# The two halves of a batch, put through an attention kernel in separate PSUM banks and interleaved on every engine

## The chip, the cores and the metric

The kernel runs on one core of a Trainium2 chip, as one program with one instruction list for each engine. The metric is the device time of one execution, in microseconds (us). The kernel before takes 324.29 us, the median of three executions (323.27, 324.29 and 326.67).

## What is computed

The input `x` has 16 sequences of 256 steps with 64 channels. The reference, cut to what matters:

```python
# 1. one transformer layer over 130 tokens: 129 spectrum bins and the last step
amp = jnp.abs(jnp.fft.rfft(x, axis=1))
src = jnp.concatenate([x[:, -1:, :], amp], axis=1) + pos_encoding
src = layer_norm(src + mha(src, l_in, l_out), ln1_g, ln1_b)          # 8 heads of 8
src = layer_norm(src + relu(src @ ff_w1.T + ff_b1) @ ff_w2.T + ff_b2, ln2_g, ln2_b)
out = mha(src, m_in, m_out)                                          # only the last token is used
tau = jnp.clip(softplus(out[:, -1:, :]) / 10.0, 0.01, 1.0)
# 2. a window mean of 32 steps, weighted by powers of tau: 225 positions
powers = tau[:, 0, :, None] ** seq
h = jnp.einsum('bdk,blkd->bld', powers / powers.sum(-1, keepdims=True), xw)
# 3. linear attention, 4 heads of 32: softmax of the keys over positions
context = jnp.einsum('bhld,bhle->bhde', k, v)
h = h + jnp.einsum('bhde,bhld->bhle', context, q) @ W_out + b_out   # q, k, v of layernorm(h)
# 4. 8 experts of 128, the two best of each position
gate_scores = n @ Wg + bg                                            # n = layernorm(h)
mask = jax.nn.one_hot(jax.lax.top_k(gate_scores, 2)[1], 8).sum(axis=-2)
y = gelu(einsum('td,edh->teh', n, W1) + b1) @ W2 + b2
out = h + einsum('ted,te->td', y, mask)
```

## The kernel before

The 16 sequences are 8 pairs (two sequences share the 128 partitions), and four pairs are a half: `h` is 0 or 1. A quad `c` is two pairs, `b` is a sequence, and `u` counts 32 pieces of attention scores, 16 in each half.

Every engine has its own list of steps, written out by hand, with a function for each step (`scores(u)`, `feed_step(h, cl, q)`, `choose(h)`, ...), and the same name stands for a step's part on each engine. The lists meet in semaphores: a step waits until a counter has reached a number, and adds one to its own at its end. An engine takes its list strictly in order, so whatever stands behind a waiting instruction waits with it. The order is thus set by the lists, and by the eight PSUM banks: a matmul that writes a bank has to wait until the bank's last result was read.

A half goes through these steps. The line numbers are those of the kernel before.

- Spectrum (L1167), amplitude, query and key projections (L1185, L1197).
- `scores` (L1242, TensorE), whose row maxima VectorE takes (L687). The maxima are transposed and added to the queries (VectorE, and GpSimd L327), so that the softmax is shifted.
- `shifted_scores` (L1289), ScalarE's exponential `weights` (L435), `weighted` (L1309, L1311), VectorE's `divide`.
- `attention_out` (L1324), then a layer norm: `centred` (L1330, ScalarE's squares L443), `variance` (L1337, ScalarE's square root L449, VectorE's reciprocal L781), `normalised` (L1344, VectorE's product L789, and ScalarE's addition of the bias L455). `feed_step` is the feed-forward in two layers (L1360, ScalarE's relu L463, L1364), and a second norm of the same steps follows.
- The chain of tau, for the last token alone: `tau_query` (L1371), `tau_keys`, `tau_scores` (L1388, ScalarE's exponential L474), `tau_context`, `tau_values`, `tau_out` (L1408, ScalarE's exponential and logarithm L480, L482). VectorE then makes the window's weights and scans the window, and ScalarE writes `hT`.
- Second attention: a norm (L1428, L1439), `key_projection` (L1448), `key_max` (VectorE L911) and exponential (ScalarE L515), transposes, `gram` (L1475), `context` (L1482, VectorE L937), `queries_in` (L1492), `mix` (L1498, VectorE L944), `residual` (L1507, L1509, VectorE L956).
- A norm, `norm2_transposed` (L1523), `gates` (L1535), VectorE's choice of the two experts (`choose`, 16 instructions from L999), `mask_rows` (L1547, copied by ScalarE L551 or by VectorE L1017).
- For each tile `t` of one pair (0 to 3 are half 0): eight `up_step` (L1562, L1563), a gelu each (ScalarE L560), four `down_step` (L1573, with the experts' second bias in L1577), VectorE's fold (L1024), `back` (L1590), VectorE's addition (L1031) and SyncE's store.

In the lists before, half 1's scores run interleaved with half 0's shifted scores, one sequence ahead (`AHEAD = 1`):

```python
            for b in range(2 * HALF):
                n = 2 * HALF + AHEAD + b
                shifted_scores(b)
                if n < B:
                    scores(2 * n)
                if b >= 2:
                    weighted(b // 2 - 1, b % 2)
                if n < B:
                    scores(2 * n + 1)
```

The `elif h` branch of `scores(u)` lets a piece of half 1 start only when the maximum of the piece before it has been taken, since all of them write banks 0 and 1 (`score_bank`). VectorE's `weight_scales` is 13 small instructions (L749 to L761) on the experts' weights.

## Time and profile before

| | |
|---|---|
| median of three executions | 324.29 us |
| the profiled execution | 326.67 us |
| its span on the core | 324.9 us |
| TensorE busy | 259.9 us (80%) |
| ScalarE, VectorE, GpSimd busy | 147.6, 143.2, 37.3 us |
| mean granted TensorE clock | 0.858 |
| chain that ended last | TensorE 68%, VectorE 16%, ScalarE 11% |

The profiled execution is the slowest of the three, and 1.77 us of it lie around its span. "Busy" is the time in which the engine has an instruction in work, and a matmul under a lower clock is busy for longer. The granted clock is the share of full speed that the chip gave TensorE. The chain that ended last is followed from the last instruction back, each time to what released it, so its shares say on whom the end waited.

### The profile page before, as it was taken

How to read it: one execution, taken by the hardware profiler on the slowest of the kernel's cores; microseconds unless marked ns; L12 is line 12 of the kernel's file. 1: busy time of each engine (PE TensorE's matmuls, PEld its weight loads, DVE VectorE, ACT ScalarE, POOL GpSimd, SP SyncE). 2: the span in 40 equal slices, each digit the busy share in tenths (PEclk: the TensorE clock that was granted, in tenths of full speed). 3: DMA queues.
4: the chain of work that ended last, by engine and by line, in shares of the span. 5: the costliest groups of instructions: out<-in, count | busy, mean ns of one | idle time of the engine just before them, and what ended most of it. 6: DMA issues, size and time to landing. Idle time of an engine off the chain costs nothing.

```text
span 324.9 us, 5804 instructions
## 1 busy us (share of the span) xinstructions
PE 259.9 (80%) x2408; PEld 170.2 (52%) x2408; DVE 143.2 (44%) x341; ACT 147.6 (45%) x267; POOL 37.3 (11%) x70
## 2 busy tenths in 40 slices
PE   2987977888898985779186877957785998999994
PEld 2755756767675662456063667836672243333332
DVE  3344652255435136224755583576394184111111
ACT  1456522131348224453546341556028963666640
POOL 6003223000500000007800000030000000000000
PEclk9997895599999998589657777896876998999999
DMA  8540000000000000000000000000000000000001
GB/s 220 181 169 2 2 3 0 2 3 4 3 2 2 2 0 0 2 0 0 1 0 2 0 1 2 0 0 0 2 1 0 2 14 16 0 16 14 16 14 28
DMA packets 8777, 5.91 MB, mean 18 GB/s; under 512 B 8112, under 2 KB 8112, under 8 KB 8624
## 3 DMA queue, kind: packets, MB, share of 16 engines
q1 hardware_dynamic: 8320, 3.77, 4.2%
q10 hardware_dynamic: 432, 1.79, 1.6%
q8 instruction: 19, 0.31, 0.4%
q14 instruction: 6, 0.05, 0.1%
HBM read 4.63 MB, written 0.92 MB: 17 GB/s over the span
## 4 chain that ended last, share of the span: by engine, by line
PE 68%; DVE 16%; ACT 11%; issue 3%; DMA 1%; SPq 0%; DVEq 0%; ACTq 0%
PE psum L1573 9%; PE psum L1242 5%; PE psum L1562 5%; PE psum L1309 5%; PE psum L1563 4%; PE psum L1289 3%; PE psum L1360 3%; PE psum L1167 2%; PE psum L1448 2%; PE psum L1590 2%; PE psum L1364 2%; PE psum L1428 2%; DVE mbuf L687 2%; PE psum L1185 2%; PE psum L1311 2%
## 5 line engine op out<-in xcount | busy, mean ns | idle before, releaser
L560 ACT ACTIVATE early<-psum,pk_att,scale 128x450 f32<-128x450 f32 x64 | 42.9, 723 | 20.7 <-PE psum L1563 20.6
L687 DVE TENSOR_REDUCE mbuf<-psum 128x4 f32<-128x520 f32 x32 | 21.7, 696 | 26.5 <-PE psum L1242 26.5
L435 ACT ACTIVATE arena<-psum 128x1040 f32<-128x1040 f32 x16 | 16.6, 1036 | 34.2 <-PE psum L1289 34.2
L1573 PE MATMUL psum<-early,pk_ffn 128*32 128x450 f32 x256 | 30.9, 565 | 0.0
L1562 PE MATMUL psum<-arena,amp 128*128 128x450 f16 x64 | 24.7, 387 | 5.1 <-ACT early L560 3.7
L1242 PE MATMUL psum<-arena 32*128 32x130 f32 x256 | 23.5, 348 | 5.8 <-DVE mbuf L687 4.6
L1563 PE MATMUL psum<-arena,amp 128*128 128x450 f16 x64 | 24.4, 382 | 0.0
L1242 PEld LDWEIGHTS psum<-arena 32*128 32x128 f32 x256 | 18.4, 229 | 11.0 <-issue 9.1
L1024 DVE COPY arena<-psum 128x450 f32<-128x450 f32 x8 | 5.0, 627 | 41.1 <-PE psum L1577 41.1
L1562 PEld LDWEIGHTS psum<-arena,amp 128*128 128x128 f16 x64 | 6.5, 102 | 29.2 <-ACT early L560 21.4
L1289 PE MATMUL psum<-arena 32*128 32x130 f32 x256 | 17.8, 327 | 1.0 <-ACT arena L435 1.0
L1309 PE MATMUL psum<-arena 128*32 128x130 f32 x512 | 18.4, 286 | 0.0
L1289 PEld LDWEIGHTS psum<-arena 32*128 32x128 f32 x256 | 14.5, 219 | 3.0 <-issue 1.9
L463 ACT ACTIVATE arena<-psum,pk_enc 128x260 f32<-128x260 f32 x16 | 7.6, 476 | 18.3 <-PE psum L1360 18.3
L1309 PEld LDWEIGHTS psum<-arena 128*32 128x32 f32 x512 | 13.7, 113 | 3.0 <-issue 1.4
L1167 PE MATMUL psum<-pk_dft,arena 128*128 128x256 f32 x32 | 10.0, 474 | 5.9 <-DMA arena<-x_dram 5.9
L327 POOL TENSOR_TENSOR arena<-arena,mT 128x260 f32<-128x260 f32 x14 | 9.6, 717 | 39.7 <-DVE mT L698 39.7
L1360 PE MATMUL psum<-early,pk_enc 128*128 128x260 f32 x32 | 11.7, 462 | 1.6 <-ACT early L455 0.9
L728 DVE RECIPROCAL rden<-psum 128x130 f32<-128x130 f32 x8 | 7.7, 965 | 10.1 <-PE psum L1311 10.1
L515 ACT ACTIVATE arena<-psum,km 128x225 f32<-128x225 f32 x16 | 7.0, 445 | 11.3 <-DVE km L911 11.3
L1364 PE MATMUL psum<-arena,pk_enc 128*128 128x260 f32 x32 | 10.9, 425 | 1.2 <-ACT arena L463 0.8
L1167 PEld LDWEIGHTS psum<-pk_dft,arena 128*128 128x128 f32 x32 | 7.5, 244 | 7.6 <-issue 6.2
(245 smaller groups left out, 493.1 us busy)
## 6 DMA issues: line engine op xcount, KB each, us to landing
pk_enc<-pack_enc_dram SPq DMA_DIRECT2D x1, 1061.5 KB, 7.4
arena<-x_dram SPq DMA_DIRECT2D x4, 256.0 KB, 4.3
out_dram<-arena SPq DMA_DIRECT2D x16, 56.0 KB
pk_ffn<-pack_ffn_dram ACTq DMA_DIRECT2D x1, 768.0 KB, 5.5
pk_qkv<-pack_qkv_dram SPq DMA_DIRECT2D x1, 690.0 KB, 5.7
pk_att<-pack_att_dram ACTq DMA_DIRECT2D x1, 658.0 KB, 4.0
pk_dft<-pack_dft_dram ACTq DMA_DIRECT2D x1, 320.0 KB, 3.3
out_dram<-arena SPq DMA_DIRECT2D x8, 0.5 KB
```

What stands on the lines that cost most here:

```text
L435: nc.scalar.activation(ET[:, b % 4, :, :, :].rearrange("p i g n -> p i (g n)"), psum[:, S_BANK:S_BANK + TILES, 0:GR * TOK], ACT.Exp, scale ...
L560: nc.scalar.activation(hid[:, t % 2, e, :], bank[up_bank(t, e)][:, 0:2 * LOUT], ACT.Gelu, bias=col["eb1"][:, e:e + 1], scale=inv_up).then_ ...
L687: nc.vector.tensor_reduce(mbuf[:, b // (2 * HALF), :].rearrange("p (i r) -> p i r", r=32)[:, two, at:at + GR], psum[:, k:k + 2, 0:GR * TOK ...
L1167: last = mm(bank[c][:, L * jj:L * jj + L], xl[:, t, P * j:P * j + P], dft[:, t, :], start=t == 0, stop=t == 1)
L1242: last = mm(bank[k + e][:, TOK * g:TOK * g + TOK], Qs[h][32 * i:32 * i + 32, n, g, 0:P], Ks[h][32 * i:32 * i + 32, n, g, :], start=True, s ...
L1289: last = mm(bank[S_BANK + i][:, TOK * g:TOK * g + TOK], Ks[h][32 * i:32 * i + 32, n, g, 0:P], Qs[h][32 * i:32 * i + 32, n, g, :], start=Tr ...
L1309: mm(o[r:r + VCOL, :], w, ET[:, b % 4, k, g, :], start=k == 0, stop=False)
L1360: mm(bank[FF1_BANKS[h][q % 2]][:, 0:2 * TOK], ff1[:, q, :], enc[0][:, 2 * c:2 * c + 2, :], start=True, stop=True).then_inc(S["ff1_done"], 1)
L1364: last = mm(bank[FF2_BANKS[h][cl]][:, 0:2 * TOK], ff2[:, q - 1, :], relu[:, c % 2, q - 1, :], start=q == 1, stop=q == 4)
L1562: mm(ps, up_a[:, e, :], xa[:, 2 * t:2 * t + 2, :], start=True, stop=False)
L1563: mm(ps, up_b[:, e, :], xb[:, 2 * t:2 * t + 2, :], start=False, stop=True).then_inc(S["up_done"], 1)
L1573: mm(bank[Y_BANK][r:r + 32, 0:2 * LOUT], down[:, e, 32 * c:32 * c + 32], hid[:, t % 2, e, :], start=k == 0, stop=k == E_N // 2 - 1 and e % ...
```

## The change

Every step gets PSUM banks of its own half: the norms, the feed-forward, the chain of tau and the gates of half 1 write other banks than those of half 0, and half 1's scores use the four score banks that half 0 used (`score_bank`). With that the lists of all engines are written out anew.

- Half 1's quads are projected during half 0's shifted scores. Its scores wait until half 0's attention has been divided (`exp_done`, `ot_ready`), and then run between half 0's `attention_out`, `centred`, `variance`, `normalised` and `feed_step`. Its shifted scores run beside the rest of half 0's feed-forward and its second norm.
- Half 0's chain of tau starts right after half 1's `attention_out`, and its steps stand ahead of half 1's feed-forward. `weight_scales` moves ahead of it on VectorE.
- Half 0's gates, `choose`, mask rows and tiles start ahead of half 1's `context`, `queries_in`, `mix` and `residual`, which are spread between the tiles' steps. A tile's first `up_step` waits for its own mask row, not for those of four tiles.
- ScalarE's addition of the norms' biases (L455) is gone: the biases are folded into those of the next products, which `out_bias` computes with five one-column matmuls instead of one. The experts' second bias moves from `down_step` (two matmuls of 450 columns for a tile) to `back` (four of 64).
- Half 0's tiles take 2 banks in turn for their `up_step`, where there were 3, and half 1's 5 where there were 4. At the end both last `back` stand behind the last `down_step`.

The program of TensorE opens with the spectrum, as it did before.

The line numbers in these rows of the order after are those of the changed kernel. The first place is on TensorE, in the attention: before, half 1's scores (L1242) stand between half 0's shifted scores (L1289) and weighted sums (L1309, L1311).

```order
L1289 MATMUL psum<-arena 128x130 x8
L1242 MATMUL psum<-arena 128x130 x4
L1309 MATMUL psum<-arena 32x130 x16
L1311 MATMUL psum<-EL,VL 128x130
L1242 MATMUL psum<-arena 128x130 x4
```

After, half 1's scores (L1314) and its leftover tokens' scores (L1329) stand between `attention_out` (L1406), `centred` (L1412), `variance` (L1419) and `normalised` (L1426) of half 0.

```order
L1314 MATMUL psum<-arena 128x130 x8
L1406 MATMUL psum<-early,pk_enc 128x260 x2
L1314 MATMUL psum<-arena 128x130 x8
L1412 MATMUL psum<-arena,pk_enc 128x260 x2
L1314 MATMUL psum<-arena 128x130 x8
L1419 MATMUL psum<-arena,pk_enc 32x260 x2
L1314 MATMUL psum<-arena 128x130 x8
L1329 MATMUL psum<-arena 32x130 x32
L1314 MATMUL psum<-arena 128x130 x12
L1426 MATMUL psum<-arena,pk_enc 128x260 x2
```

So the neighbours of half 1's scores are now the steps of half 0's first norm, and half 0's attention is over.

The second place is on VectorE, before half 0's experts: the four copies into the tiles' input (L986) are followed by half 1's context (L930, L937) and mix (L944), and then by the choice (L999 and on).

```order
L986 COPY arena<-arena 64x450 x4
L930 RECIPROCAL rks<-ksum 128x8
L937 SCALAR_TENSOR_TENSOR arena<-psum,rks,pk_att 128x128 x8
L944 TENSOR_TENSOR arena<-psum,pk_att 128x512
L999 TENSOR_TENSOR arena<-psum,bg 113x128
L1000 TENSOR_TENSOR arena<-psum,arena 113x128
L1003 TENSOR_REDUCE topm_m<-arena 113x16
L1004 TENSOR_TENSOR arena<-arena,topm_m 113x128
```

After, the last instructions of half 0's choice (L1028 to L1031) stand ahead of those copies (L1004), and half 1's context (L948, L955) and mix (L962) come behind.

```order
L1028 TENSOR_TENSOR arena<-arena 113x128
L1029 TENSOR_SCALAR nm<-arena 113x16x24
L1031 TENSOR_SCALAR nm<-arena 113x16x8
L1004 COPY arena<-arena 64x450 x4
L948 RECIPROCAL rks<-ksum 128x8
L955 SCALAR_TENSOR_TENSOR arena<-psum,rks,pk_att 128x128 x8
L962 TENSOR_TENSOR arena<-psum,pk_att 128x512
```

The choice moved past the wait for half 1's context and mix.

The third place is on TensorE at the same time: before, half 0's transposes (L1523) and gates (L1535) are followed by half 1's context (L1482), queries (L1492), mix (L1498) and residual (L1507).

```order
L1523 MATMUL psum<-identh,arena 128x113 x16
L1535 MATMUL psum<-gate,arena 113x16 x16
L1482 MATMUL psum<-pk_att,arena 128x256 x4
L1492 MATMUL psum<-pk_att,arena 128x64 x8
L1498 MATMUL psum<-pk_att,arena 128x64 x4
L1507 MATMUL psum<-arena 113x128
```

After, half 0's mask rows (L1626) and first `up_step` (L1645, L1646) come ahead of half 1's context (L1565).

```order
L1559 MATMUL psum<-arena 64x128
L1626 MATMUL psum<-identh,nm 32x113 x16
L1645 MATMUL psum<-arena,amp 128x450
L1646 MATMUL psum<-arena,amp 128x450
L1565 MATMUL psum<-pk_att,arena 128x256 x4
```

The experts of half 0 no longer stand behind half 1's second attention.

The diff, cut to its core:

```diff
-Q_BANK, K_BANK = 0, 4
-SL_BANK, MT_BANK, KL_BANK = (5, 0), (5, 0), (4, 1)
+Q_BANK, K_BANKS = 0, (4, 0)
+SL_BANK, MT_BANK, KL_BANK = 5, 5, 4
...
-ENC_BANKS = ((0, 1), (2, 3))
-FF1_BANKS, FF2_BANKS = ((0, 0), (2, 0)), ((1, 1), (3, 1))
-Y_BANK, O_BANK, GATE_BANKS = 3, 7, (0, 5)
+ENC_BANKS = ((0, 1), (4, 5))
+FF1_BANKS, FF2_BANKS = ((0, 0), (4, 6)), ((1, 1), (5, 7))
+TAU_BANKS, TOKEN_BANKS = (0, 6), (1, 7)
+Y_BANK, O_BANK, GATE_BANKS = 3, 2, (0, 4)
...
-        return (0, 1, 2, 4)[e % 4] if t >= HALF else (E_N * t + e) % 3
...
+        return (0, 1, 4, 5, 6)[(E_N * (t - HALF) + e) % 5] if t >= HALF else e % 2
...
-        return 0 if u >= 4 * HALF else (2, 6)[u % 2]
+        return (2, 6)[u % 2]
...
             left_queries_keys(0)
+            shift(0)
             left_inputs(1)
...
-            def normalised(k, h):
-                for c in range(2 * h, 2 * h + 2):
-                    act.wait_ge(S[f"lnn_ready{k}"], c + 1)
-                    nc.scalar.activation(enc[k][:, 2 * c:2 * c + 2, :], lnn[:, 2 * c:2 * c + 2, :], ACT.Identity,
-                                         bias=col[f"b{k + 1}"]).then_inc(S[f"enc_ready{k}"], 1)
...
+            norm2_transposed(0)
+            keys(6)
+            keys(7)
             gram(1)
-            norm2_transposed(0)
+            mask_rows(0)
+            hidden(0)
...
-                    nc.vector.tensor_tensor(two_of(lnn, c), two_of(zc, c), bank[ENC_BANKS[h][cl]][:, 0:2 * TOK],
-                                            ALU.mult).then_inc(S[f"lnn_ready{k}"], 1)
+                    nc.vector.tensor_tensor(two_of(enc[k], c), two_of(zc, c), bank[ENC_BANKS[h][cl]][:, 0:2 * TOK],
+                                            ALU.mult).then_inc(S[f"enc_ready{k}"], 1)
...
             attention_out(1)
+            weight_scales()
+            tau_query(0)
...
+            choose(0)
             norm2_transposed(0)
             context(1)
             mix(1)
-            choose(0)
...
+                if n == 0 and h:
+                    pe.wait_ge(S["exp_done"], b)
+                    pe.wait_ge(S["ot_ready"], b // 2)
...
             def out_bias():
-                mm(bank[0][:, 0:1], col["wo"], col["bv"], start=True, stop=True).then_inc(S["boe_done"], 1)
+                pe.wait_ge(S["ld_enc"], 16)
+                pe.wait_ge(S["v_ready"], 3)
+                pe.wait_ge(S["vl_ready"], 1)
+                products = ((col["wo"], "bv"), (ff1[:, 0, :], "b1"), (ff1[:, 1, :], "b1"), (col["wq2"], "b2"), (col["wv2"], "b2"))
+                for n, (w, v) in enumerate(products):
+                    last = mm(bank[0][:, n:n + 1], w, col[v], start=True, stop=True)
+                last.then_inc(S["boe_done"], 1)
...
-                    pe.wait_ge(S["mk_ready"], HALF if t < HALF else PAIRS)
+                    pe.wait_ge(S["mk_ready"], t + 1)
...
-                    for c in range(2):
-                        last = mm(bank[Y_BANK][32 * c:32 * c + 32, 0:2 * LOUT], b2r[:, 32 * c:32 * c + 32],
-                                  xb[:, 2 * t:2 * t + 2, :], start=False, stop=True)
...
-                pe.wait_ge(S["h2_ready"], QUADS)
...
-                        last = mm(bank[O_BANK][0:CH, n:n + D], yT[:, t % 2, a:a + CH], col["fold"], start=True, stop=True)
+                        mm(bank[O_BANK][0:CH, n:n + D], yT[:, t % 2, a:a + CH], col["fold"], start=True, stop=False)
+                        last = mm(bank[O_BANK][0:CH, n:n + D], xb[:, 2 * t + bb, STEP * ch:STEP * ch + CH], b2r[:, :],
+                                  start=False, stop=True)
...
+            down_step(7, 3)
+            back(6)
+            back(7)
```

## Rows read from the trace of the kernel before

**Rows 1.** Windows by stage: length; busy us (instructions) of each engine; clock; DMA.
```profile
0.00:45.40 45.40, 34.97 (x320) 26.20 (x320) 20.72 (x42) 21.17 (x47) 10.38 (x34) 0.92 0.32 103
45.40:82.00 36.60, 29.89 (x519) 24.81 (x519) 14.77 (x25) 7.54 (x8) 4.78 (x7) 0.77 0.01 3
82.00:132.50 50.50, 41.35 (x602) 28.25 (x594) 22.68 (x41) 23.31 (x36) 5.22 (x8) 0.94 0.01 1
132.50:165.90 33.40, 22.09 (x96) 14.99 (x96) 16.59 (x62) 14.79 (x28) 13.78 (x20) 0.76 0.00 1
165.90:209.40 43.50, 35.83 (x200) 29.54 (x200) 23.81 (x68) 18.28 (x43) 0.00 (x0) 0.74 0.00 1
209.40:247.70 38.30, 25.92 (x174) 20.58 (x174) 26.37 (x63) 16.80 (x38) 3.09 (x1) 0.80 0.00 1
247.70:324.90 77.20, 69.84 (x506) 25.86 (x506) 18.31 (x43) 45.72 (x71) 0.00 (x0) 0.94 0.06 13
```

**Rows 2.** Chain that ended last, half 1's scores: start us, length us, what.
```profile
48.24 0.71 DVE mbuf L687
...
51.42 1.25 PE psum L1242 x8
```

**Rows 3.** Timeline of TensorE at 53.6 us, idle time before in brackets.
```profile
53.65 0.59 PE L1242 MATMUL psum<-arena 32*128 32x130 f32 x2 [0.99 <-DVE mbuf L687]
```

**Rows 4.** Groups by line: busy us, mean ns of one; idle before.
```profile
L455 ACT ACTIVATE early<-arena,pk_enc 128x260 f32<-128x260 f32 x8 | 3.7, 503 | 6.6 <-DVE arena L789 6.6
...
L781 DVE RECIPROCAL arena<-arena 64x260 f32<-64x260 f32 x4 | 7.1, 1770 | 4.5 <-ACT arena L449 4.5
...
L755 DVE RECIPROCAL scale<-scale 128x3 f32<-128x3 f32 x1 | 0.2, 176 | 0.0
...
L749 DVE TENSOR_SCALAR wmax<-wmax 128x5 f32<-128x5 f32 x1 | 0.1, 147 | 0.0
```

**Rows 5.** Chain that ended last, from half 0's tau scores to its tau.
```profile
136.34 2.03 PE psum L1360 x4
...
143.06 0.47 ACT prob L474 x2
...
148.75 0.64 PE psum L1360 x2
...
151.76 1.08 PE psum L1330 x4
...
155.05 1.28 ACT L480
```

**Rows 6.** Chain that ended last, half 1's second attention to the first gelu.
```profile
227.87 0.98 PE psum L1482 x4
...
230.12 2.15 PE psum L1492 x16
...
232.94 1.98 PE psum L1498 x8
...
247.73 0.74 ACT early L560
```

**Rows 7.** Timeline: half 0's expert choice begins, and its mask rows.
```profile
235.55 0.28 DVE L999 TENSOR_TENSOR arena<-psum,bg 113x128 f32<-113x128 f32 x1
...
241.58 1.82 ACT L551 CAST arena<-psum 32x450 f16<-32x450 f32 x4 [8.69 <-PE psum L1547]
```

**Rows 8.** Chain that ended last: one residual piece, and two tiles' `back`.
```profile
207.93 0.22 PE psum L1507 x2
...
299.35 0.86 PE psum L1590 x8
...
307.43 0.86 PE psum L1590 x8
```

**Rows 9.** Groups by line: the bias matmuls in `down_step`.
```profile
L1577 PE MATMUL psum<-arena,b2r 128*32 128x450 f16 x16 | 2.9, 353 | 0.0
```

**Rows 10.** Timeline: the mask rows of half 1's four tiles.
```profile
272.45 2.24 DVE L1017 CAST arena<-psum 32x450 f16<-32x450 f32 x4
```

More of the change, by code:

```diff
@@ new lines, in _ @@
+            queries(2, 1)
+            weights(0)
+            weights(1)
+            queries(3, 0)
+            weights(2)
+            weights(3)
+            weights(4)
+            weights(5)
+            weights(6)
+            queries(3, 1)
+            weights(7)
+            values(2)
+            values(3)
+            centred(0, 0)
+            variance(0, 0)
+            relu_step(0, 0, 0)
+            relu_step(0, 0, 1)
+            relu_step(0, 0, 2)
+            relu_step(0, 0, 3)
@@ L587, in _ @@
             variance(0, 1)
-            centred(1, 0)
-            variance(1, 0)
-            normalised(0, 1)
-            normalised(1, 0)
-            tau_query(0)
-            for q in range(4):
-                relu_step(1, 0, q)
-            tau_scores(0)
-            for q in range(4):
-                relu_step(1, 1, q)
+            tau_scores(0)
+            relu_step(1, 0, 0)
+            relu_step(1, 0, 1)
+            relu_step(1, 0, 2)
+            relu_step(1, 0, 3)
+            tau_out(0)
@@ L1037, in _ @@
+            score_max(1)
+            tokens(2)
+            score_max(2)
+            score_max(3)
+            squares(3)
+            score_max(4)
+            score_max(5)
+            score_max(6)
+            score_max(7)
+            score_max(8)
+            score_max(9)
+            score_max(10)
+            score_max(11)
+            score_max(12)
+            left_values(0)
             left_max(0)
-            for u in range(4 * HALF - 2, 4 * HALF):
-                score_max(u)
+            score_max(13)
@@ L1040, in _ @@
+            score_max(14)
+            score_max(15)
             max_rows(0)
             shift(0)
[L1042 to L1057 removed]
@@ new lines, in _ @@
+            score_max(21)
+            score_max(22)
+            score_max(23)
+            variance(0, 0)
+            score_max(24)
+            score_max(25)
+            score_max(26)
+            normalised(0, 0)
+            score_max(27)
+            score_max(28)
+            score_max(29)
+            score_max(30)
+            left_max(1)
+            score_max(31)
+            max_rows(1)
+            feed_forward(0, 0)
+            shift(1)
+            feed_forward(0, 1)
+            divide(4)
@@ L1662, in _ @@
-            weighted(PAIRS - 1, 0)
+            keys_in(0, 1)
+            queries(0, 1)
+            keys_in(1, 0)
+            scores(0)
+            scores(1)
+            queries(1, 0)
+            scores(2)
+            scores(3)
+            keys_in(1, 1)
+            scores(4)
+            scores(5)
+            queries(1, 1)
+            scores(6)
+            scores(7)
+            values(0)
+            scores(8)
+            scores(9)
+            left_values(0)
+            scores(10)
@@ new lines, in _ @@
+            weighted(0, 1)
+            shifted_scores(4)
+            keys_in(3, 0)
+            weighted(1, 0)
+            shifted_scores(5)
+            weighted(1, 1)
+            shifted_scores(6)
+            queries(3, 1)
+            weighted(2, 0)
+            shifted_scores(7)
+            keys_in(3, 1)
+            weighted(2, 1)
+            values(2)
+            weighted(3, 0)
+            weighted(3, 1)
+            values(3)
+            out_bias()
+            left_values(1)
+            scores(16)
@@ new lines, in _ @@
+            scores(17)
+            attention_out(0)
+            scores(18)
+            scores(19)
+            centred(0, 0)
+            scores(20)
+            scores(21)
+            variance(0, 0)
+            scores(22)
+            scores(23)
+            left_scores(1)
+            scores(24)
+            scores(25)
+            scores(26)
+            normalised(0, 0)
+            scores(27)
+            scores(28)
+            feed_step(0, 0, 0)
+            scores(29)
+            scores(30)
@@ L1745, in _ @@
-            back(PAIRS - 2)
-            for k in range(E_N // 2):
-                down_step(PAIRS - 1, k)
-            back(PAIRS - 1)
+            up_step(1, 4)
+            up_step(1, 5)
+            up_step(1, 6)
+            up_step(1, 7)
+            down_step(0, 0)
+            down_step(0, 1)
+            down_step(0, 2)
+            down_step(0, 3)
+            up_step(2, 0)
+            up_step(2, 1)
+            down_step(1, 0)
+            down_step(1, 1)
+            down_step(1, 2)
```

797 lines of the change are left out of this document (443 added, 354 removed).

## The prediction

> **What bounds the kernel now.** I read the page first: TensorE is busy for 259.9 of 324.9 us and holds 68% of the chain that ended last, at a mean clock of 0.858. A sum over the whole span hides the stages, so the next view was the windows, cut at six places where half 0 goes from one stage to the next: its first maxima, the end of half 1's scores, half 0's `tau_query` (132.5 us), its window (165.9), its residual (209.4), the first gelu (247.7). The reader is to see in each row two kinds of loss: length less TensorE's busy time, and a clock under 1 [rows 1]. The first and third stages lose mostly idle time and the last very little, at clocks of 0.92 to 0.94. The second, fourth, fifth and sixth stand at 0.74 to 0.80.
>
> Then the chain tells why. While half 1's scores run, VectorE's maximum of 0.71 us stands between one group of eight score matmuls and the next [rows 2], and TensorE is idle for 0.99 us [rows 3]. The eight take 1.25 us there. So TensorE waits often and briefly, at a low clock. In the fourth to sixth stages the chain goes through a hand-over for nearly every step of one half, and what stands between is the other half's work in the wrong place.
>
> **The change part by part.** I carry half 0's milestones from before to after, and the tail from there.
>
> *To half 0's `tau_query` (132.5 us before).* The spectrum's input arrives at 5.9 us in both. TensorE's work of the first three stages is 34.97 + 29.89 + 41.35 = 106.2 us as it was clocked, and 34.97 x 0.92 + 29.89 x 0.77 + 41.35 x 0.94 = 94.1 at full clock [rows 1]. Half 1's first norm leaves this part, and four one-column matmuls of `out_bias` and the transposes ahead of `tau_query` enter it: I set these even. A stage's clock weighs idle and busy time alike, so I take 98 of the 94.1 to 106.2. The waits that the new order leaves are seven as far as I see: maximum to transpose and shift to shifted scores in each half, the first exponential of each half, and one of the norm that scores don't cover. At the 0.99 us of [rows 3] that is 6.9. For clock lost around them I add 3. Sum 5.9 + 98 + 6.9 + 3 = **114**, with 107 (94.1, the same waits, no dips) and 122 (106.2) as bounds. The new wait in half 1's `scores` for half 0's exponentials and divisions holds up everything behind it on TensorE, since the list is in order. What covers it are half 1's `values` and `left_values`, just ahead; the last `divide` is then late by one 0.99 at most, and it is one of the seven. The bias additions on ScalarE that vanish take 503 ns each, eight in all [rows 4], and only the last two of a norm could be on the path; I credit 0 of the 0 to 0.9 per norm.
>
> *From `tau_query` to `hT` of half 0 (33.4 us).* Three removals. The scores' matmuls end at 136.34 and the exponential starts at 143.06, because half 1's relus are ahead on ScalarE; a table load of 1.28 has to stay, and a maximum and its scaling, some 0.6 by the small instructions of [rows 4] and their hand-over (an estimate); together 1.9, so 6.72 - 1.9 = 4.8 goes. From 148.75 to 151.54 half 1's feed-forward stands ahead of `tau_out`: 2.8. From there to 155.05 come half 1's `centred`, squares and square root with its own table load ahead of tau's last exponential: 3.3 [rows 5]. What is late next: `weight_scales` ahead of `tau_query`, 13 instructions of 147 to 176 ns [rows 4], 2.3 with the gaps; half 1's reciprocal of 1.77 [rows 4] between tau's exponential and its normalisation, 1.5 net; its `centred` and `normalised`, 1.0 (one L1330 row is 1.08); two feed steps, 1.1 (0.64 is a pair's part) [rows 5]. 33.4 - 10.9 + 5.9 = **28.4**.
>
> The trace shows tau's exponential at 155.05 follow its 1.28 us load without a gap. The Trainium skill ("ScalarE: Activation LUTs", section "What ACT_TABLE_LOAD costs") says that a switch of sets costs 1283 ns and a drain of some 1380 ns besides. By that the one load that leaves this path would give 1.4 us more, an estimate from the page; the trace's 1.28 fits the first half of the rule and shows no drain.
>
> *From `hT` to the residual of half 0 (43.5 us).* Its steps stay in their order, half 1's tau beside them as before. Half 1's second norm is now partly inside: +1.5, between 0 and the 3.3 that it costs in the stage before. **45**.
>
> *From the residual to the first gelu (38.3 us).* The gates are done at 227.87 [rows 6], yet VectorE begins the choice at 235.55 [rows 7], because half 1's context and mix are ahead in its list and wait for TensorE and ScalarE: 7.7 goes. Four mask rows take 1.82, of which the first `up_step` now needs one: 1.4 [rows 7]. From the end of these copies (243.4) a first product needs some 0.7 to be ready; the first gelu comes at 247.73 [rows 6], behind half 1's norm 2 on ScalarE. Of these 3.7 a load of 1.28 stays: 2.4 goes. 38.3 - 11.5 = **26.8**.
>
> *The tail (77.2 us).* Into it comes half 1's second attention: `context` (0.98 for half of it, 2.0 in all), `queries_in` 2.15, `mix` 1.98 [rows 6] at the low clock, and 16 residual pieces of 0.22 [rows 8] at the full one or twice that. Bounds 6.6 and 13.1; I take 10, as all these rows but the residual's are slow ones. Against that, TensorE is idle for 7.4 of the 77.2 [rows 1], mostly in the first tile, which half 1's work can fill: -4. Both last `back` behind each other: +1. **84.2**. The bias in `back`: L1577 is 16 instructions over 2.9 us, pipelined to 0.2 a tile [rows 9]; four matmuls of one pass replace it, where `back` has eight passes in 0.86 [rows 8]. So a tile gets between 0.2 less and 0.7 more; I take half of `back`'s, less 0.2, as nearest in form: 0.2, or 2 in all. The new order gives waits that I can't see: 2, between 0 and 6. New banks, a load issued later and the moved clearing of buffers cost nothing by themselves; the input's transfers are over in the first stage.
>
> Sum: 114 + 28.4 + 45 + 26.8 + 84.2 + 4 = 302.4 us of span. With the 1.8 around it 304.2, and scaled from the profiled 326.67 to the median 324.29: **302 us**, 7% less. Of the gain 18.5 come from the first part, 5 from tau's and 11.5 from the one before the gelu; 1.5 go to the part between these two and 11 to the tail.
>
> **The rivals.** *The clock stays low in the interleaved stretches (slower).* The second stage is just such an interleave of two halves, and ran at 0.77 [rows 1]. At that clock the first part is 98 / 0.77 = 127 instead of 101 with its dips, +26, and four tiles beside half 1's attention at 0.80 instead of 0.94 cost +6: **333 us**. It decides from a mean clock of about 0.79 in the first part downwards; against it speaks that the norm's matmuls now fill the 0.99 us gaps, and that the first and third stages have 0.92 and 0.94. The Trainium skill ("TensorE: Matmul & The Clock Gate", section "A second HAM failure mode: psum-queue depth-cycling") tells of a kernel that cycles its PSUM banks, with short idle times between groups of matmuls, whose clock then swings; by that rule the change, which cycles more banks, could go this way.
>
> *Half 1's chain sets the end.* Its scores now wait for half 0's attention, so it starts late. If its mask rows come no earlier than at 272.45 [rows 10], four tiles of 8.08 (299.35 to 307.43) [rows 8] and an end of some 6 follow: 311 of span, **310 us**. The tail then shows TensorE waiting for mask rows in tile 4.
>
> *The halves are serialised.* The waits between half 0's attention and half 1's scores eat what the interleave gives, and half 0's `tau_query` comes at 132 as before: **320 us**. That is the change not doing what it says, and it shows as idle time before half 1's scores.
>
> *All holes filled.* TensorE at a clock of 1 in the first part (107 to 110) and no idle time in the tail: **288 us**.
>
> **How the numbers follow.** Forecast 0.58 (295 to 309), half 1's chain 0.12, serialised 0.12, all filled 0.08, low clock 0.10. Executions of before differ by 1%, so a difference under that can't be told from none. The range from 288 to 320 leaves out the low clock and the far ends of two others. Faster by over 1% (under 321): 0.58 + 0.12 + 0.08 and half of the serialised case, rounded to 0.83; within 1%: 0.07; slower: 0.10.
>
> **What would show it.** Half 0's `tau_query` at 107 to 122 us with a clock over 0.88 before it; the tau exponential within 3 us of its scores; the choice on VectorE right after the gates; the first gelu at 205 to 222; a tail of 80 to 90. I am wrong if the clock in the first part is under 0.8, if TensorE waits for several us ahead of half 1's scores, or if tile 4 waits for its mask rows.

## The result, and the profile after

The changed kernel takes 0.866 of the time before, with a 95% interval of 0.861 to 0.871; applied to the 324.29 us that the prediction started from, that is 281 us. Forecast were 302, with a range of 288 to 320. The direction was right and the gain nearly twice the one forecast. The twelve executions of the changed kernel lie between 280.5 and 288.4 us (median 286.1), longer where the mean granted clock is lower (0.939 to 0.905), and the ratio is that of the faster ones. By the medians of all executions (286.1, and 326.4 before) it is 0.877. So a difference of 2% between two of the kernels below is read from their stages and not from their totals.

The profiled execution took 282.56 us, with a span of 280.7. These are its windows, cut at the prediction's milestones of half 0: `tau_query`, the end of `hT`, the residual, the first gelu, the end. The columns are those of [rows 1].

```profile
0.00:112.74 112.74, 101.64 (x1433) 76.51 (x1434) 56.66 (x111) 43.69 (x66) 19.91 (x49) 0.94 0.14 43
112.74:140.01 27.27, 21.34 (x91) 15.32 (x90) 15.13 (x58) 11.32 (x24) 13.47 (x20) 0.80 0.00 0
140.01:180.98 40.97, 33.49 (x214) 25.32 (x214) 26.99 (x75) 19.17 (x45) 0.00 (x0) 0.88 0.00 1
180.98:205.01 24.03, 14.55 (x112) 10.68 (x112) 16.95 (x41) 13.72 (x35) 3.09 (x1) 0.87 0.00 1
205.01:280.70 75.69, 70.06 (x587) 36.15 (x585) 27.05 (x63) 49.22 (x76) 0.00 (x0) 1.00 0.06 13
```

Beside the prediction's terms (before from [rows 1], all in us of span):

| part | before | forecast | measured | missed by |
|---|---|---|---|---|
| to `tau_query` | 132.5 | 114 | 112.7 | -1.3 |
| to `hT` | 33.4 | 28.4 | 27.3 | -1.1 |
| to the residual | 43.5 | 45 | 41.0 | -4.0 |
| to the first gelu | 38.3 | 26.8 | 24.0 | -2.8 |
| tail | 77.2 | 84.2 + 4 | 75.7 | -12.5 |
| span | 324.9 | 302.4 | 280.7 | -21.7 |

The first two parts are right to 1.3 us, and the first carries 20 us of the gain. More than half of the miss is in the tail: it has half 1's second attention inside now, and is still shorter than before. Its clock is 1.00 where it was 0.94. Another 6.8 us were missed in the two parts ahead of it.

The chain that ended last shows two of the steps that were forecast as late next in tau's part. `weight_scales` stands in it from its first instruction (L765) to its last (L777), and half 1's reciprocal (L797, 1.77 in [rows 4]) ahead of tau's normalisation:

```profile
112.62 0.09 DVE wmax L765
...
114.84 0.17 DVE scale L777
...
117.60 1.69 DVE arena L797
```

In the tail, the same view shows half 1's context (L1565), queries (L1575) and mix (L1581) between the up steps (L1645, L1646) of tile 0, and the 32 down matmuls of a tile in one row of 3.16 us:

```profile
203.50 2.78 PE psum L1565 x8
...
210.78 1.73 PE psum L1575 x16
...
213.27 1.02 PE psum L1581 x8
...
221.20 3.16 PE psum L1659 x32
```

So part of half 1's work falls into time in which TensorE would have waited for a gelu. Not all of it does: ScalarE's timeline, with its idle time in brackets, has the second gelu wait for 0.97 us behind the context, and a later one for 3.19 us behind the residual.

```profile
206.70 4.84 ACT L543 ACTIVATE early<-psum,pk_att,scale 128x450 f32<-128x450 f32 x7 [0.97 <-PE psum L1646]
...
219.25 2.72 ACT L543 ACTIVATE early<-psum,pk_att,scale 128x450 f32<-128x450 f32 x4 [3.19 <-PE psum L1646]
```

VectorE's choice begins 15.4 us after half 0's residual, where it was 26.1 ([rows 7], and the residual at 209.4). The gates (L1616) are done at 194.13, 13.2 us after the residual, where it was 18.5 (227.87), and the choice (L1017) follows 2.3 us later, behind VectorE's copies for half 1's keys:

```profile
193.16 0.97 PE L1616 MATMUL psum<-gate,arena 128*113 128x16 f16 x16
...
196.38 0.28 DVE L1017 TENSOR_TENSOR arena<-psum,bg 113x128 f32<-113x128 f32 x1
```

### The profile page after: what moved, and what is told of

Same layout as the page of the kernel before. It is cut to its first block, busy times and chain, and to the rows that moved or that the text cites. A ratio compares the mean times of both kernels' runs of the same rounds, so it can differ in the third digit from the quotient of the medians.

```text
span 280.7 us, 5839 instructions
## 1 busy us (share of the span) xinstructions
PE 241.1 (86%) x2432; PEld 164.0 (58%) x2432; DVE 142.8 (51%) x346; ACT 137.1 (49%) x242; POOL 36.5 (13%) x70
## 4 chain that ended last, share of the span: by engine, by line
PE 74%; DVE 15%; ACT 6%; issue 3%; DMA 2%; SPq 0%; DVEq 0%
PE psum L1659 9%; PE psum L1314 6%; PE psum L1381 5%; PE psum L1645 5%; PE psum L1646 4%; PE psum L1361 4%; PE psum L1231 3%; PE psum L1440 3%; PE psum L1672 3%; PE psum L1531 2%; PE psum L1383 2%; DVE arena L797 2%; PE psum L1565 2%; PE psum L1444 2%; DMA arena<-x_dram 2%
## 5 line engine op out<-in xcount | busy, mean ns | idle before, releaser
L543 ACT ACTIVATE early<-psum,pk_att,scale 128x450 f32<-128x450 f32 x64 | 41.9, 727 | 15.8 <-PE psum L1646 15.5
L1659 PE MATMUL psum<-early,pk_ffn 128*32 128x450 f32 x256 | 26.4, 545 | 0.0
L1645 PE MATMUL psum<-arena,amp 128*128 128x450 f16 x64 | 23.0, 359 | 1.5 <-ACT early L543 1.3
L711 DVE TENSOR_REDUCE mbuf<-psum 128x4 f32<-128x520 f32 x32 | 21.0, 694 | 5.7 <-PE psum L1314 5.7
L1646 PE MATMUL psum<-arena,amp 128*128 128x450 f16 x64 | 22.8, 356 | 0.0
L1314 PE MATMUL psum<-arena 32*128 32x130 f32 x256 | 18.0, 293 | 1.6 <-DVE mbuf L711 1.5
L442 ACT ACTIVATE arena<-psum,folded_bias 128x260 f32<-128x260 f32 x16 | 7.6, 476 | 22.6 <-PE psum L1440 22.6
L1042 DVE COPY arena<-psum 128x450 f32<-128x450 f32 x8 | 5.0, 626 | 26.5 <-PE psum L1659 26.5
L1314 PEld LDWEIGHTS psum<-arena 32*128 32x128 f32 x256 | 14.6, 185 | 6.2 <-issue 5.3
L1659 PEld LDWEIGHTS psum<-early,pk_ffn 128*32 128x32 f32 x256 | 7.8, 109 | 13.9 <-issue 11.9
L1361 PE MATMUL psum<-arena 32*128 32x130 f32 x256 | 14.7, 330 | 0.4 <-ACT arena L417 0.3
L1645 PEld LDWEIGHTS psum<-arena,amp 128*128 128x128 f16 x64 | 6.3, 99 | 14.6 <-ACT early L543 6.8
L1531 PE MATMUL psum<-arena,pk_att 128*128 128x450 f32 x16 | 9.2, 674 | 5.4 <-ACT arena L498 4.7
L1361 PEld LDWEIGHTS psum<-arena 32*128 32x128 f32 x256 | 11.5, 213 | 3.6 <-issue 2.3
L1440 PE MATMUL psum<-early,pk_enc 128*128 128x260 f32 x32 | 12.2, 471 | 1.7 <-issue 1.3
```

The source lines that it names most:

```text
L543: nc.scalar.activation(hid[:, t % 2, e, :], bank[up_bank(t, e)][:, 0:2 * LOUT], ACT.Gelu, bias=col["eb1"][:, e:e + 1], scale=inv_up).then_ ...
L711: nc.vector.tensor_reduce(mbuf[:, b // (2 * HALF), :].rearrange("p (i r) -> p i r", r=32)[:, two, at:at + GR], psum[:, k:k + 2, 0:GR * TOK ...
L1314: last = mm(bank[k + e][:, TOK * g:TOK * g + TOK], Qs[h][32 * i:32 * i + 32, n, g, 0:P], Ks[h][32 * i:32 * i + 32, n, g, :], start=True, s ...
L1361: last = mm(bank[S_BANK + i][:, TOK * g:TOK * g + TOK], Ks[h][32 * i:32 * i + 32, n, g, 0:P], Qs[h][32 * i:32 * i + 32, n, g, :], start=Tr ...
L1440: mm(bank[FF1_BANKS[h][q % 2]][:, 0:2 * TOK], ff1[:, q, :], enc[0][:, 2 * c:2 * c + 2, :], start=True, stop=True).then_inc(S["ff1_done"], 1)
L1645: mm(ps, up_a[:, e, :], xa[:, 2 * t:2 * t + 2, :], start=True, stop=False)
```

## The experiments

They are read by the same windows. The changed kernel has 112.7, 27.3, 41.0, 24.0 and 75.7 there.

**The changed kernel once more**, as the measure for the others.

> The changed kernel itself, as the measure for the three others on the same chip. From its twelve executions so far: 280.5 to 288.4 us with a mean granted clock of 0.905 to 0.939, the longer the lower the clock.

Measured: 0.877 (0.870 to 0.883), median 286.9 us; the interval hardly meets that of the first measurement. Its profiled execution has the middle parts longer, at a lower clock:

```profile
140.65:184.81 44.16, 36.32 (x214) 27.65 (x214) 27.09 (x75) 19.06 (x45) 0.00 (x0) 0.81 0.00 1
184.81:209.61 24.80, 15.22 (x112) 11.46 (x112) 16.99 (x41) 13.72 (x35) 3.09 (x1) 0.82 0.00 1
```

So the 45 us forecast from `hT` to the residual nearly come true in an execution whose clock there is 0.81, and 41.0 belongs to 0.88; the kernels below with unchanged code in this part give 43.9 to 44.2 at 0.81, 45.3 at 0.77 and 41.0 at 0.87. The tail (75.99) doesn't move with it: the three kernels below that leave it as it is give 75.8 to 75.9, so tails of the changed kernel can be compared to some 0.3 us.

**One pair of score banks.** Half 1's scores keep their new place, but write one pair of banks.

```diff
-        return (2, 6)[u % 2]
+        return 2 if u >= 4 * HALF else (2, 6)[u % 2]
...
-                    pe.wait_ge(S["max_ready"], u - 1)
+                    pe.wait_ge(S["max_ready"], u if u > 4 * HALF else u - 1)
```

> The changed kernel, but half 1's scores write one pair of banks, so that each piece waits for the maximum of the piece before it, as in the kernel before; their place in the order stays. Theory (the neighbours fill the gaps, not the banks): with norm steps only between every second piece, 15 waits of some 0.7 to 1.0 us come, of which half have cover: 4 to 7 us slower than the changed kernel, 0.88 to 0.89. Rival A (the banks alone made the first part faster): 10 us or more, 0.90 and over, and the clock of this stretch falls under 0.85. Rival B (the order alone): under 2 us, 0.872 or less.

Measured: 0.937 (0.929 to 0.946). `tau_query` comes at 131.2 us, 18.5 later, at a clock of 0.86:

```profile
0.00:131.20 131.20, 112.86 (x1432) 83.60 (x1433) 58.15 (x109) 43.71 (x66) 19.87 (x49) 0.86 0.12 37
```

The timeline has the waits of [rows 3] again, and behind them eight score matmuls take 1.23 us, as the 1.25 of [rows 2]:

```profile
68.53 1.23 PE L1314 MATMUL psum<-arena 32*128 32x130 f32 x8 [0.90 <-DVE mbuf L711]
```

My theory (the neighbours fill the gaps) fell, and the price of rival A came: with the norm's steps beside them, the waits for one pair of banks still cost nearly all of this part's gain. Most of these short waits cost twice, by themselves and by the lower rate of what follows: of half 1's 16 groups of eight, 12 take 1.23 or 1.24 us and four take 0.72.

**Scores apart.** Two pairs of banks, but half 1's scores stand together, ahead of half 0's norm.

```diff
-            scores(17)
-            attention_out(0)
-            scores(18)
-            scores(19)
-            centred(0, 0)
+            scores(17)
+            scores(18)
+            scores(19)
...
+            scores(31)
+            attention_out(0)
+            transposed_max(1)
+            centred(0, 0)
```

> The changed kernel with both pairs of score banks, but all 16 pieces of half 1's scores stand ahead of half 0's attention_out, and its first norm and feed-forward behind them, on TensorE and VectorE. Theory after the run with one pair (two pairs alone decide the first part): the maxima of 0.70 us set the pace of the scores, 16 x 0.7 = 11 us for 6 us of TensorE's work, and the norm's hand-overs lie open: half 0's tau query 8 to 12 us later than in the changed kernel, a ratio to before of 0.90 to 0.91. Rival (the banks alone): 0 to 3 us later, 0.875 or less.

Measured: 0.921 (0.916 to 0.925), `tau_query` at 124.1 us, 11.4 later: as expected, at the upper end (the total is above the 0.90 to 0.91, with the middle parts at clocks of 0.76 to 0.81). TensorE idles for 0.28 us between pairs of pieces, and then 3.74 us for the norm's reciprocal, which nothing covers now:

```profile
77.75 1.32 PE L1314 MATMUL psum<-arena 32*128 32x130 f32 x16 [0.28 <-DVE mbuf L711]
...
88.57 1.24 PE L1426 MATMUL psum<-arena,pk_enc 32*128 32x260 f32 x4 [3.74 <-DVE arena L797]
```

So the first part needs both: without the second pair 18.5 of its 20 us are lost, without the interleaving 11.4 (the two overlap, so they don't add up).

**The experts behind half 1's attention**, as in the kernel before, on all three engines.

```diff
             gram(1)
-            mask_rows(0)
-            up_step(0, 0)
             context(1)
...
+            queries_in(1)
+            mix(1)
+            residual(1)
+            mask_rows(0)
+            up_step(0, 0)
```

> The changed kernel, but half 0's choice, mask rows and first tiles stand behind half 1's context, queries, mix and residual again, on all three engines. Theory (half 1's second attention is hidden in the time in which tile 0 waits for its gelus, so moving it costs nothing): 8 us of the choice's wait come back and the 8 us of work are no longer hidden, of which the holes take some back: 10 to 14 us slower than the changed kernel, a ratio to before of 0.90 to 0.91. Rival (the prediction's sum: the tail pays some 10 us for the moved work): only 1 to 4 us slower, 0.87 to 0.88.

Measured: 0.898 (0.893 to 0.904), and the last two parts are

```profile
184.88:219.78 34.90, 24.13 (x173) 19.18 (x172) 23.63 (x57) 14.29 (x36) 3.09 (x1) 0.85 0.00 1
219.78:290.40 70.62, 64.25 (x524) 28.57 (x524) 20.22 (x48) 48.87 (x75) 0.00 (x0) 0.97 0.07 14
```

The way to the gelu is 10.9 us longer (10.1 against the changed kernel once more), and the choice begins 26.0 us after the residual, as in the kernel before. The tail is 5.1 shorter (5.4). Together that is 4.7 to 5.8 us, between my theory (10 to 14) and its rival (1 to 4). So the moved work costs the tail 5.1 to 5.4 us, not the 0 of my theory. In the prediction its price is the 10 less the 4 of idle time that it fills, a net 6; the rival that I wrote down left the 4 out. A tail without any of that work takes 70.6, against 77.2 before: 6.6 us come from what else changed in it, for which the prediction added 5.

**Down and up steps alternating again** in tiles 5 to 7.

```diff
+            for t in (5, 6, 7):
+                for k in range(E_N // 2):
+                    up_step(t, 2 * k)
+                    up_step(t, 2 * k + 1)
+                    if k == 0 and t > 5:
+                        back(t - 2)
+                    down_step(t - 1, k)
```

> The changed kernel, but for tiles 5 to 7 the up steps and the down steps of the tile before alternate again, two up steps, then eight down matmuls (as in the kernel before). Theory: a change between up and down steps costs TensorE time, so rows of 32 down matmuls (3.16 us, against 4 x 0.89 before) and long rows of up steps are worth 0.7 us a tile: three tiles come out 2 us later, a ratio to before of 0.872, and the chain shows 0.89 for eight down matmuls and 0.30 for the up step behind them. Rival (the gain of the tail is the fifth bank and the clock alone): no change within 0.5 us, and eight down matmuls take 0.79.

Measured: the total is 0.891 (0.884 to 0.898), but its middle parts ran at a low clock (45.3 us at 0.77). The tail is 78.92 us, 3.2 longer (2.9 against the changed kernel once more), and its chain shows the alternation:

```profile
257.02 0.89 PE psum L1659 x8
257.92 0.30 PE psum L1645
...
279.50 0.64 DVE arena L1042
```

Eight down matmuls take 0.89 there and 0.79 in a row of 32; the up matmul behind them 0.30, and 0.19 behind another one. That is 0.4 + 0.3 a tile by rows, 2.2 for three. The tail shows 0.7 to 1 us more than that, and 0.7 of it is VectorE's fold of tile 6 (L1042) with its hand-overs, for which TensorE waits in this order ahead of tile 7's row.

**The opposite edit in the kernel before**: rows of down steps in its last three tiles, and five banks for half 1's up steps.

```diff
+            for t, n in ((5, 2), (6, 3), (7, 5)):
+                for e in range(E_N):
+                    up_step(t, e)
+                    if e == n - 1:
+                        back(t - 2)
+                        for k in range(E_N // 2):
+                            down_step(t - 1, k)
```

> The kernel before, with the order of the changed kernel in its last three tiles alone: all 32 down matmuls of a tile in one row, the up steps in rows of two to six, and five banks in turn for the up steps instead of four. Theory (changes between up and down steps cost TensorE time): 2.0 to 3.2 us faster, a ratio of 0.990 to 0.994, and 32 down matmuls take 3.16 us. Rival (the gain of the tail is the clock): no change within 0.5 us.

Measured: by time alone it can't be told from before (median 325.7 against 326.6). The tail is 74.43 us, 2.7 shorter, the other parts as before within 0.2. All of it lies behind the `back` of tile 3, from which the end is 30.9 us away where it was 33.6 (the windows of before and of this kernel; banks and rows can't be told apart here, the run ahead of this one changes the rows alone):

```profile
291.27:324.90 33.63, 28.72 (x221) 10.86 (x220) 4.93 (x9) 15.85 (x24) 0.00 (x0) 1.00 0.08 18
...
291.70:322.60 30.90, 26.69 (x221) 12.38 (x220) 4.92 (x9) 14.99 (x24) 0.00 (x0) 0.99 0.09 20
```

Both kinds of row stand in one chain (L1573 is the down step there):

```profile
289.77 0.89 PE psum L1573 x8
...
292.57 3.16 PE psum L1573 x32
```

**Useless work in tile 0 of the kernel before.** 16 matmuls in the wait for the first gelu, two after each later up step.

```diff
             for e in range(E_N):
                 up_step(0, e)
+                if e == 2:
+                    filler(16)
+                elif e > 2:
+                    filler(2)
```

> The kernel before, with 26 matmuls that nobody reads (fp16, 450 columns, into a free bank) between the up steps of tile 0: 16 in the wait for the first gelu (3.7 us idle), two after each of the five later up steps. That is 5 us of TensorE's work at full clock, some two thirds of half 1's second attention. Theory (a stretch that looks busy at a low clock was waiting for gelus and has room): no change, or up to 1 us faster since the clock stays up, and the first down step still starts 5.5 to 6.2 us after the first gelu. Rival (busy is busy, as in the prediction's sum, which saw 3.7 us of room there): the five later up steps take the fillers' time, 2 us slower or more.

Measured: 0.9955 (0.992 to 0.9995). The first gelu is at 245.69 and the first down step at 251.67, 5.98 later (5.77 before, 247.73 to 253.50); the timeline has the fillers as L1728:

```profile
242.81 4.37 PE L1728 MATMUL psum<-arena,amp 128*128 128x450 f16 x16
...
247.40 0.54 PE L1728 MATMUL psum<-arena,amp 128*128 128x450 f16 x2
...
251.67 0.96 PE L1573 MATMUL psum<-early,pk_ffn 128*32 128x450 f32 x8
```

Some 5 us of TensorE's work cost nothing. The first ten us of the tail, for all of TensorE before and for the fillers alone here:

```profile
247.73:257.73 10.00, 9.22 (x46) 2.85 (x46) 1.59 (x3) 9.75 (x16) 0.00 (x0) 0.73 0.01 2
...
245.69:255.69 10.00, 4.21 (x18) 1.56 (x16) 1.00 0.01 2
```

TensorE was busy for 9.2 of them, at a clock of 0.73 and in step with the gelus, and still had room for 4.2 us of fillers. So the room wasn't the 7.4 us of idle time that the prediction saw in [rows 1]: of these, 0.8 lie here and 4.2 in the last 9.5 us of the kernel. The tail as a whole, 75.8 instead of 77.2, says nothing of the fillers, since the next run has the same 75.8 with the tail's code untouched. The profile before has a low clock in one stretch behind half 1's mask rows, and the next run has not:

```profile
273.14:277.70 4.56, 4.56 (x24) 1.20 (x28) 1.56 (x3) 1.72 (x3) 0.00 (x0) 0.63 0.14 29
...
272.64:277.20 4.56, 4.56 (x32) 1.45 (x32) 1.56 (x3) 2.83 (x5) 0.00 (x0) 1.00 0.12 25
```

So 1.4 us of the 77.2 belong to that execution; the rows of down steps above were read with this stretch at 0.63 and 0.62 in both profiles.

**Useless work ahead of half 0's window, in the kernel before.**

```diff
             variance(1, 1)
+            filler(3)
             normalised(1, 1)
+            filler(6)
             tau_query(1)
+            filler(2)
             tau_keys(1)
```

> The kernel before, with 11 matmuls that nobody reads (128 by 256 columns, into a free bank) in three waits of TensorE between half 1's last norm and half 0's window (2.5, 4.5 and 1.4 us idle). Theory (TensorE's low clock behind these waits comes from the waits, and makes the next matmuls twice as long): although TensorE gets 5 us more work, the first centred rows and key projections of the second attention run at full clock, 16 passes of the first in 1.8 to 2.2 us instead of 3.4, and the kernel is 1 to 4 us faster, a ratio of 0.988 to 0.997. Rival (the clock there doesn't come from the waits): 0 to 3 us slower and the rows as before.

Measured: 0.995 (0.992 to 0.998), so more work made the kernel faster, if only by half a per cent. The chain of before has

```profile
166.70 3.43 PE psum L1428 x16
```

and the filled kernel, in which the line moved,

```profile
166.50 1.76 PE psum L1432 x16
```

The part from `hT` to the residual is 41.8 instead of 43.5, at a clock of 0.84 instead of 0.74; the one behind it is 0.8 longer, at 0.77 instead of 0.80.

**The changed kernel with its waits filled.** 27 such matmuls in seven of TensorE's waits.

```diff
             tau_scores(0)
+            filler(4, 3)
             normalised(0, 1)
...
             key_projection(5)
+            filler(9, 1)
             key_projection(6)
...
             gram(1)
+            filler(6, 1)
             mask_rows(0)
```

> The changed kernel with 27 matmuls that nobody reads (128 by 256 columns, into free banks) in TensorE's waits between half 0's tau scores and its first tile, some 12 us of such work at full clock. Theory (the spread of the changed kernel, and 3 to 4 us of it, is the low clock behind these waits): the clock from tau's query to the first gelu is over 0.9, the part from hT to the residual takes at most 41 us in every execution, and the median is 280 to 283 us, a ratio of 0.86 to 0.867. Rival (these parts are set by other engines whatever the clock): 285 us and more, as the fillers delay what stands behind them.

Measured: 0.862 (0.857 to 0.867), median 280.8 against the 286.9 of the changed kernel once more, measured side by side; beside the ratio of the first measurement (0.866) no gain can be told. The part to the first gelu has a clock of 1.00 and takes 22.5 us instead of 24.0 to 24.8; the two ahead of it stay at 0.87 and 0.88, short of the 0.9 expected, and the one to the residual takes 43.3 in the profiled execution, so my claim for every execution fell, and the gain of the total doesn't show in that part.

```profile
138.49:181.75 43.26, 36.88 (x226) 28.48 (x226) 27.08 (x75) 18.97 (x45) 0.00 (x0) 0.88 0.00 1
181.75:204.22 22.47, 19.73 (x147) 15.13 (x146) 17.76 (x46) 13.53 (x35) 3.09 (x1) 1.00 0.00 1
```

**`weight_scales` early**, first alone and then with the fillers. The edit of the first run:

```diff
             shift(1)
+            weight_scales()
             feed_forward(0, 1)
...
             attention_out(1)
-            weight_scales()
             tau_query(0)
```

> The changed kernel, but the experts' weight scales are computed some 25 us earlier: GpSimd's reduction ahead of its shift of half 1, VectorE's 13 small instructions behind its own shift, where it idles for 12 us. Theory (these 13 instructions are on the path to half 0's tau): 2.0 to 2.4 us faster than the changed kernel, 0.858. Rival (half 1's norm is then what tau waits for): 0 to 0.8 us.

Measured alone: 0.884 (0.878 to 0.891), with 43.9 us at 0.81 in the part from `hT` to the residual. The part from `tau_query` to `hT` is 26.8 instead of 27.3: the rival was right, since half 1's `centred` and reciprocal are late next.

> The same with fillers, and with the experts' weight scales computed some 25 us earlier. Theory (with the clock held up, the part from tau's query to hT is VectorE's, so that its 13 instructions count now): 0.5 to 1.5 us faster than the kernel with fillers alone, 279 to 282 us. Rival (half 1's norm takes their place): the same within 0.5 us.

Measured with the fillers: 0.854 (0.849 to 0.859), median 277.6 us, the fastest kernel of the study. The profiled execution is a long one (282.97 us), with `tau_query` at 115.6 us where the fillers alone had 112.0. The part behind it is 24.9 instead of 26.5, 1.7 us shorter where the theory had 0.5 to 1.5. In both runs the 13 instructions are gone from it, and only with the fillers did that give more than half a microsecond, in the one execution that was profiled.

**No second bias of the experts.**

```diff
-                        mm(bank[O_BANK][0:CH, n:n + D], yT[:, t % 2, a:a + CH], col["fold"], start=True, stop=False)
-                        last = mm(bank[O_BANK][0:CH, n:n + D], xb[:, 2 * t + bb, STEP * ch:STEP * ch + CH], b2r[:, :],
-                                  start=False, stop=True)
+                        last = mm(bank[O_BANK][0:CH, n:n + D], yT[:, t % 2, a:a + CH], col["fold"], start=True, stop=True)
```

> The changed kernel without the experts' second bias, which `back` adds with four fp16 matmuls a tile: this term of the output is left out. The prediction priced it at 0.4 us a tile (0.2 net of the two matmuls taken out of the down steps). By the chain of the changed kernel, where these four take 0.03 each and the fold's matmuls beside them 0.22 instead of 0.11: 0.3 us a tile, the tail 2.0 to 2.8 us shorter. Rival (they hide in the loading of weights): 0 to 0.8 us.

Measured: 0.873 (0.868 to 0.879), too near to read. The tail is

```profile
205.22:279.70 74.48, 68.58 (x555) 34.38 (x553) 27.05 (x63) 49.15 (x76) 0.00 (x0) 0.98 0.06 13
```

1.2 us shorter than in the profile after, 0.15 a tile. The 2.0 to 2.8 that I expected came from a wrong reading: 0.22 us stands in the chain for two of the fold's matmuls, so each takes 0.11, as in [rows 8]. The two matmuls that the change took out of `down_step` stood for 0.2 a tile, so the move of the bias costs nothing, where the prediction paid 2.

## Why the prediction was wrong

**The step that failed is the sum of the tail**, 84.2 + 4 where 75.7 came: it priced the new order of the tiles' own steps at +5, and that order made the tail shorter. Its terms, as the runs have them:

- *The tiles' own steps, +1 for the last `back`, +2 for the bias and +2 for waits of the new order.* Without the moved work the tail takes 70.6 against 77.2, so where the sum has +5 the runs have -6.6: 11.6 of the 12.5 us missed. The last `back` costs its 1: the end is 6.4 us behind the last down step, 5.4 before. The bias costs 0. The waits didn't come: from the first down step to the last (221.2 to 274.3 us) TensorE is idle for 0.04 us in all. What I put at nothing has the other sign: the new order puts a tile's down steps in one row. Three tiles of it are worth 2.7 us in the kernel before and 2.9 to 3.2 in the changed one. The first four tiles have rows of 8 to 32 down matmuls too, where they had rows of eight alone: ten rows fewer, at the 0.2 us a row of the chains some 2 us, an estimate that no run tests. And 1.4 of the 77.2 are the low clock of one execution. With the 1 of the `back` taken off, these make some 5 to 6 of the 6.6; the rest I can't split. The chain of before had the number, in tile 7's row beside the 0.89 of eight, and I didn't ask for it:

```profile
313.56 0.89 PE psum L1573 x8
...
316.36 3.16 PE psum L1573 x32
```

- *The work moved in, +10, less 4 of idle time that it fills.* The net 6 is near the 5.1 to 5.4 that it costs, but by luck. I read the room from the column of busy time and put it "mostly in the first tile"; of its 7.4 us only 0.8 lie there. The room was in busy time, at a clock of 0.73 and in step with the gelus, where 4.2 us of useless work cost nothing.

**The part before the gelu**, 2.8 us too long in the forecast, has a second mis-sized term. I gave the choice 7.7 us, its wait behind the gates. It came 10.7 us earlier, since the gates come 5.3 us earlier too and 2.3 of a new wait stay. From the choice to the first gelu it is 8.6 us instead of 12.2, the 3.6 near the 3.8 forecast.

**The clock from `hT` to the residual** is a third, smaller error. I carried TensorE's rows over at the rates of before. That is right when the clock stays low (44.2 at 0.81 against 45 forecast) and 4 us too much when it doesn't. In the kernel before the fillers show where the low clock at the start of this part comes from: with the waits ahead of it filled, the same passes take 1.76 instead of 3.43 us; in the changed kernel, fillers at other places left the part at 0.88. What decides between 0.77 and 0.88 from one execution to the next, with the same code, stays open.

**What held.** The first part was forecast at 114 and came at 112.7: 101.6 us of busy time for the 98 and 3, and 5.2 of idle time behind the input for the waits of 6.9. It has the gain for the reason given, an end to the small waits around half 1's scores; that the second pair of banks carries so much of it was not in the argument. Tau's part lost the steps that were named, but its 28.4 are partly luck: `weight_scales`, 2.3 in the sum, was worth 0.5 when a run moved it away, and a second table load left the path that I didn't name. The 155.05 that I read as tau's exponential is the start of that load of 1.28 us (the exponential starts at 156.35), which the square root ahead of it had made necessary. The choice no longer waits for half 1's context and mix; the run that puts this back has it 26.0 us after the residual again.

**The rivals.** Of the four, *all holes filled* came nearest (288). *Half 1's chain* and *the halves serialised* didn't come: TensorE's timeline shows no wait ahead of tile 4, and `tau_query` is at 112.7 and not at 132. The one on the other side, a clock that stays low, was plainly wrong: the mean rose from 0.858 to 0.927, with more banks in turn than before. The Trainium skill's rule on cycling PSUM banks ("TensorE: Matmul & The Clock Gate", section "A second HAM failure mode: psum-queue depth-cycling") pointed that way, and here the trace says the opposite of what I made of it: the part with two pairs of banks in turn runs at 0.94, with one pair at 0.86. The page names the short idle times between groups as what swings the clock, and that half of it agrees; here more banks remove them. The other rule that I weighed ("ScalarE: Activation LUTs", section "What ACT_TABLE_LOAD costs") would have given 1.4 us more in tau's part, which missed by 1.1; the second load that left it is enough for that. No load in the two profiles shows the drain: ScalarE's copy ahead of the first gelu ends at 203.70, the load starts at 203.71 us, and the gelu at 205.01, 1.28 us and a hand-over later.

## What to carry to other kernels

When an order is written out anew, price the neighbours of each step too, for example small matmuls of one kind in a long row instead of rows of eight: here that term decided the tail and stood at nothing. Price work that moves beside a wait by what the stage then takes, and look for the room in busy time as well: a stretch that looks busy at a low clock and in step with another engine has some. Look for short waits first where TensorE is the bound, since the matmuls behind them can run at the lower rate too; a second set of banks for a product that another engine reduces, and other work between its pieces, removed them here, and neither did it alone.

## What was not expected of the hardware

- Useless matmuls in TensorE's waits made both kernels faster: 286.9 to 280.8 us side by side in the changed one (no gain can be told beside its first measurement), 0.5% in the one before. The granted clock was higher in stretches with or behind them (1.00 instead of 0.87 before the first gelu, 0.84 instead of 0.74 behind `hT` in the kernel before).
- A change between up steps (fp16, 128 columns of weights) and down steps (fp32, 32 columns) costs TensorE about 0.1 us each way: 0.30 against 0.19 us for the up matmul, and 0.89 against 0.79 for eight down matmuls.
- Four fp16 matmuls of 64 columns that add to a product in place cost 0.15 us a tile.
